# A mixture-of-experts decoder layer: router, dense quarter and routed experts in one stage

## What was changed

The two functions become one stage with no barrier between them; `experts` returns the parts that each engine runs behind its own dense work. The logits of block b and expert e are summed into row b*8+e of one PSUM tile, by a weight matrix that is zero elsewhere. A group's down product is cut into halves too, and three halves instead of two go into each search round. KEPT goes from 16 to 20, the record ring from 8 to 16, the results' buffers of the experts from 56 to 8, the gathered records' from 56 to 24, and buffers are shared.

```diff
-        KEPT = GROUPS // 2
-        FIRST_MOVE = 13
+        KEPT = 20
+        FIRST_MOVE = 16
+        RING = 16
...
+            pool.memset(w_lane[:, :], 0.0).then_inc(s_zero, 1)
+            pool.tensor_copy(w_lane[:, :].rearrange("p (b c) -> p b c", c=P + E)[:, :, 0:E],
+                             w_g[:, :].unsqueeze(1).to_broadcast([P, BLOCKS, E])).then_inc(s_spread, 1)
...
             def project(b, par):
                 pe.wait_ge(s_xTe, b + 1)
-                after(pe, s_rowe, b - 1)
-                pe.matmul(row_ps[par][0:E, :], w_g[:, :], xT[par][:, :, :].rearrange("d t c -> d (t c)"),
-                          start=True, stop=True).then_inc(s_row, 1)
-
-            def turn(b, par):
-                ...
+                pe.matmul(lane_ps[:, :, :].rearrange("p h t -> p (h t)"), w_lane[:, b * P:b * P + P],
+                          xT[par][:, :, :].rearrange("d t c -> d (t c)"),
+                          start=(b == 0), stop=(b == BLOCKS - 1)).then_inc(s_row, 1)
...
+            act.activation(lane_sb[:, :], lane_ps[:, :, :].rearrange("p h t -> p (h t)"), ACT.Copy)...
...
+            for h in range(HI):
+                mm = pe.transpose(logit_ps[0][:, h, :], lane_sb[:, h * P:h * P + P], ident)
...
             for n in range(DIGITS):
                 pe.wait_ge(s_cnt, n + 1)
                 pe.matmul(count_ps[:, 0:3], same_half[:, :], count[:, :], start=True, stop=True).then_inc(s_tot, 1)
-                if n % 2 == 0:
-                    up(n // 2 + 1)
-                else:
-                    down(n // 2)
+                for k in range(4 + 3 * n, 7 + 3 * n):
+                    dense(k)
...
             def name(n, u):
-                after(dve, s_stored[u], stored(n, u))
+                if n >= RING:
+                    dve.wait_ge(s_stored[n % RING], stored(n - RING))
...
+            (owner chain: experts_of) .then_inc(s_owner, 1)
+            named = RING
             for g in range(GROUPS):
-                until = min(PLACED, max(ROUND + g + 1, 3 * (g - FIRST_MOVE) + ROUND + 2))
+                until = min(PLACED, RING + g)
                 for n in range(named, until):
                     name(n, n % ROUND)
                 named = max(named, until)
                 add(g)
+                if g == KEPT:
+                    dve_ahead(dve)
             for n in range(named, PLACED):
                 name(n, n % ROUND)
-            (owner chain)
+            dve_experts(dve)
...
+        def sync_part(sp, first, end):
+            if first == 0:
+                for u in range(RING):
+                    sp.wait_ge(s_sca[u], 16 * (PLACED // RING))
+                sp.wait_ge(s_added, mem["kept"])
+            for n in range(first, end):
+                after(sp, s_res, n - AHEAD + 1)
+                if n >= ROUND:
+                    sp.wait_ge(s_xTe, n - ROUND + 1)
+                sp.dma_start(record[:, n % HELD, :], a["slots"][n * P:(n + 1) * P, :]).then_inc(s_gat[n % ROUND], 16)
...
             def down(n, u):
                 pe.wait_ge(s_w2, n + 1)
                 pe.wait_ge(s_gelu, n + 1)
+                if n < 2:
+                    pe.wait_ge(s_added, mem["groups"])
...
+                dve.wait_ge(s_y, n + 1)
+                if n >= ROUND:
+                    dve.wait_ge(s_sca[(n - ROUND) % RING], scattered(n - ROUND))
+                dve.scalar_tensor_tensor(out=res[:, u, :], in0=y_ps[u % 2], scalar=record[:, n % HELD, R_GATE:R_GATE + 1], ...
```

More of the change, by code:

```diff
@@ L935, in _, with feed_forward @@
             keep_final(BLOCKS - 2)
-def router(nc, a, x_all, cst, sh):
+def feed_forward(nc, a, x_all, cst, sh):
     ctx = ExitStack()
@@ L963, in router @@
         mhalf = sb("r_mhalf", [P, LAST * BLOCK])
-        xn_now = [sb(f"r_xn_now{i}", [P, BLOCK, D]) for i in range(2)]
         xn = sb("r_xn", [P, BLOCKS, BLOCK - 1, D])
+        xn_first = [sb(f"r_xn_first{i}", [P, D]) for i in range(2)]
         dense_xT = sb("dense_xT", [P, DENSE, P])
         dense_hT = [sb(f"dense_hT{i}", [P, FF // P, BLOCK * P]) for i in range(2)]
-        dense_y = sb("dense_y", [P, KEPT // E * BLOCK, E, D])
+        dense_y = sb("dense_y", [P, KEPT, BLOCK, D])
         dense_gate = sb("dense_gate", [P, DENSE, E])
         xT = [sb(f"r_xT{i}", [P, BLOCK, P]) for i in range(2)]
-        row = [sb(f"r_row{i}", [E, BLOCK * P]) for i in range(2)]
+        w_lane = sb("w_lane", [P, BLOCKS * (P + E)])
+        lane_sb = sb("lane_sb", [P, HI * P])
         logits = sb("logits", [P, TILES, E])
@@ L988, in router @@
         equal = sb("equal", [P, HI * P])
-        rank = sb("rank", [P, HI * P])
-        low = sb("low", [P, HI * P])
-        tie = sb("tie", [P, HI * P])
+        rank = flags[:, 0, :]
+        low = flags[:, 1, :]
+        tie = flags[:, 2, :]
         chosen = sb("chosen", [P, HI * P])
@@ L1024, in router @@
         packed = sb("packed", [P, ROUTED // ROUND])
-        record = [sb(f"record{i}", [P, REC]) for i in range(ROUND)]
+        record = [sb(f"record{i}", [P, REC]) for i in range(RING)]
         xT_ps = [pb(f"xT_ps{i}", [P, BLOCK, P]) for i in range(2)]
-        logit_ps = [pb(f"logit_ps{i}", [P, BLOCK, P]) for i in range(2)]
+        logit_ps = [pb(f"logit_ps{i}", [P, HI, P]) for i in range(2)]
         lane_ps = pb("lane_ps", [P, HI, P])
-        count_ps = pb("count_ps", [P, 8])
+        tail_ps = pb("tail_ps", [P, HI, P])
+        count_ps = tail_ps[:, 0, 0:8]
         rank_ps = pb("rank_ps", [P, TILES, E])
         total_ps = pb("total_ps", [P, TILES, E])
-        row_ps = [x[:, :, :].rearrange("p t e -> p (t e)") for x in (rank_ps, total_ps)]
         w1, w2 = sh["w1"], sh["w2"]
@@ L1046, in router @@
         s_dense_out = sem("r_dense_out")
+        s_owner = sem("r_owner")
         s_w = sem("r_w")
@@ L1057, in router @@
         s_row = sem("r_row")
-        s_rowe = sem("r_rowe")
+        s_sideways = sem("r_sideways")
+        s_zero = sem("r_zero")
+        s_spread = sem("r_spread")
         s_lg = sem("r_lg")
-        s_lge = sem("r_lge")
-        s_kept = sem("r_kept")
         s_moved = sem("r_moved")
         s_places = sem("r_places")
-        s_stored = [sem(f"r_stored{i}") for i in range(ROUND)]
+        s_stored = [sem(f"r_stored{i}") for i in range(RING)]
         s_sm = sem("r_sm")
@@ L1104, in _, with store_dense @@
             x_rows = x_all[:, :, :].rearrange("p (b t) d -> p b t d", t=BLOCK)
-            for q in range(DENSE // BLOCK):
+            def store_dense(q):
                 sp.wait_ge(s_added, E * (q + 1))
@@ L1108, in _ @@
                              x_rows[:, q * BLOCK:q * BLOCK + BLOCK, 0, :]).then_inc(s_dense_out, 16)
+            for q in range(DENSE // BLOCK - 1):
+                store_dense(q)
+            sync_experts(sp, 0, ROUND)
+            store_dense(DENSE // BLOCK - 1)
+            sync_experts(sp, ROUND, ROUTED)
             sp.wait_ge(s_dense_out, 16 * (DENSE // BLOCK))
@@ L1132, in store @@
                 pool.indirect_dma_start(a["slots"], bass.IndirectOffsetOnAxis(ap=place_i[:, n:n + 1].bitcast(U32), axis=0),
-                                        record[u][:, :], None).then_inc(s_stored[u], 16)
+                                        record[n % RING][:, :], None).then_inc(s_stored[n % RING], 16)
             for n in range(PLACED):
                 store(n, n % ROUND)
-            for u in range(ROUND):
-                pool.wait_ge(s_stored[u], 16 * (PLACED // ROUND))
+            pool_experts(pool)
         @block.scalar
@@ L1146, in evacuate @@
                 act.activation(xT[par][:, :, :], xT_ps[par][:, :, :], ACT.Copy).then_inc(s_xTe, 1)
[L1148 to L1168, removed]
+            for b in range(BLOCKS):
+                evacuate(b, b % 2)
+            act.wait_ge(s_row, BLOCKS)
+            act.activation(lane_sb[:, :], lane_ps[:, :, :].rearrange("p h t -> p (h t)"), ACT.Copy).then_inc(s_sideways, 1)
             act.wait_ge(s_shift, 1)
             act.activation(logits[:, :, :], logits[:, :, :], ACT.Exp).then_inc(s_exp, 1)
-            act.wait_ge(s_kept, BLOCKS)
+            act.wait_ge(s_ln, BLOCKS)
             def move(n, u):
-                after(act, s_stored[u], stored(n, u))
+                if n >= RING:
+                    act.wait_ge(s_stored[n % RING], stored(n - RING))
                 h, l = n // LO + 1, n % LO
-                act.activation(record[u][:, 0:D], x_all[:, l * HI + h, :], ACT.Copy)
-                act.activation(record[u][:, R_NORM:R_NORM + D], xn[:, l, h - 1, :], ACT.Copy).then_inc(s_moved, 1)
+                act.activation(record[n % RING][:, 0:D], x_all[:, l * HI + h, :], ACT.Copy)
+                act.activation(record[n % RING][:, R_NORM:R_NORM + D], xn[:, l, h - 1, :], ACT.Copy).then_inc(s_moved, 1)
             def gelu(g):
@@ L1192, in keep_y @@
                 act.wait_ge(s_down, g + 1)
-                act.activation(dense_y[:, q * BLOCK:q * BLOCK + BLOCK, e, :], logit_ps[g % 2][:, :, :],
```

(221 more changed lines are left out.)

142 lines of the change are left out of this document (62 added, 80 removed).

## The computation

```python
logits = xt @ Wg; probs = softmax(logits); pT = probs.T
_, top_idx = top_k(pT, T // E)                     # each expert picks 1024 tokens
sel = zeros((E, T), bool).at[arange(E)[:, None], top_idx].set(True)
masked = where(sel, pT, -inf)
tok2exp = where(sel.any(0), argmax(masked, 0), argmax(pT, 0))
weights = take_along_axis(probs, tok2exp[:, None], 1)[:, 0]
for e in range(E):
    gate = where(tok2exp == e, weights, 0.0)
    out += gate[:, None] * (gelu(xt @ W1[e]) @ W2[e])
```

## Where the time went without the edit

| | before |
|---|---|
| median of three runs | 829.32 us (828.52 to 831.67) |
| the profiled execution, its time / its span | 828.7 us / 826.9 us |
| mean granted TensorE clock | 0.964 of full speed |
| busy: TensorE, VectorE, ScalarE, GpSimd | 85%, 79%, 64%, 65% |
| router's block loop ends, search begins | 590.95 us |
| last dense addition ends | 736.5 us |
| first scatter begins | 748.20 us |

### Profiler output for the unedited kernel

The page is one execution under the profiler, slowest core; times in us unless marked ns, Lnnn a source line. Parts: engine busy times, 40 slices in busy tenths (PEclk is TensorE's granted clock), DMA queues, the critical chain, the costliest instruction groups (busy, mean ns, idle before and its releaser), DMA issues. The chain is left out here.

```text
span 826.9 us, 33966 instructions
## 1 busy us (share of the span) xinstructions
PE 703.6 (85%) x13597; PEld 522.2 (63%) x13597; DVE 649.9 (79%) x1688; ACT 529.0 (64%) x1064; POOL 537.7 (65%) x532
## 2 busy tenths in 40 slices
PE   7868999999998888899989998859677899969970
PEld 3656766766766666666766776644344576759970
DVE  6767889989988788889999998877699786346850
ACT  4656777777877677677877787636632376526740
POOL 5837888878888878788888887631000067706775
PEclk9889999999999999999999999988989999999995
DMA  8931000000000000010001030000000023329110
GB/s 228 326 108 26 2 0 0 0 0 0 0 0 18 18 17 18 17 27 17 14 14 27 16 96 20 4 2 1 0 0 1 1 100 120 117 73 346 54 45 24
DMA packets 46309, 39.17 MB, mean 47 GB/s; under 512 B 11834, under 2 KB 41988, under 8 KB 46236
## 3 DMA queue, kind: packets, MB, share of 16 engines
q1 hardware_dynamic: 42140, 28.69, 12.1%
q0 software_dynamic: 4096, 9.50, 3.4%
HBM read 20.22 MB, written 18.46 MB: 47 GB/s over the span
## 5 line engine op out<-in xcount | busy, mean ns | idle before, releaser
L901 POOL TENSOR_TENSOR logit<-logit,top 128x1024 f32<-128x1024 f32 x128 | 243.8, 1905 | 37.5 <-DVE top L745 37.3
L624 ACT ACTIVATE probT<-probT_ps 128x512 f32<-128x512 f32 x256 | 139.2, 595 | 90.1 <-PE probT_ps L466 89.3
L745 DVE TENSOR_REDUCE top<-logit 128x16 f32<-128x1024 f32 x128 | 156.0, 1218 | 3.3
L466 PE MATMUL probT_ps<-cst,logit 128*128 128x128 f32 x1024 | 140.4, 281 | 9.9 <-ACT logit L619 8.7
L466 PEld LDWEIGHTS probT_ps<-cst,logit 128*128 128x128 f32 x1024 | 111.8, 142 | 43.2 <-issue 35.4
L619 ACT ACTIVATE logit<-logit 128x1024 f32<-128x1024 f32 x128 | 135.9, 1061 | 1.2 <-POOL logit L901 1.2
L479 PEld LDWEIGHTS out_ps<-v_bd,probT 128*32 128x32 f32 x8192 | 83.5, 110 | 64.5 <-issue 47.3
L479 PE MATMUL out_ps<-v_bd,probT 128*32 128x18 f32 x8192 | 96.9, 187 | 21.6 <-issue 8.9
L1132 POOL DMA_INDIRECT slots<-record,place_i x48 | 46.6, 970 | 89.8 <-DVE record L1476 78.8
L871 POOL TENSOR_SCALAR k_bd<-k_sb,cst 128x512 f32<-128x512 f32 x128 | 86.9, 697 | 2.3 <-issue 0.9
L453 PE MATMUL score_ps<-k_bd,q_sb 32*64 32x256 f32 x2048 | 76.0, 390 | 12.4 <-issue 8.5
(11 more groups left out here) (212 smaller groups left out, 1202.3 us busy)
## 6 DMA issues: line engine op xcount, KB each, us to landing
slots<-empty SPq DMA_DIRECT2D x1, 7224.0 KB, 30.5
f_record<-slots SPq DMA_DIRECT2D x6, 1032.0 KB, 8.9
ctx_in<-in_ctx SPq DMA_DIRECT2D x16, 256.0 KB, 2.7
w<-in_L_ffn_W SPq DMA_DIRECT2D x16, 128.0 KB, 2.4
f_record<-slots SPq DMA_DIRECT2D x8, 129.0 KB, 2.3
out<-x_all SPq DMA_DIRECT2D x4, 256.0 KB, 2.3
out<-res,f_record POOLq DMA_INDIRECT x56
cst<-in_cst SPq DMA_DIRECT2D x1, 852.0 KB, 6.4
```

What stands on the lines that cost most here:

```text
L466: mm = pe.transpose(probT_ps[:, m, :], logit[2 * w + t][:, 2 * m:2 * m + 2, :], ident)
L624: act.activation(probT[t][:, 4 * half:4 * half + 4, :], probT_ps[:, 4 * half:4 * half + 4, :], ACT.Copy).then_inc(s_pTe, 1)
L745: dve.tensor_reduce(top[2 * w + t][:, :], logit[2 * w + t][:, :, :], AX.X, ALU.max).then_inc(s_top, 1)
L901: pool.tensor_tensor(logit[2 * w + t][:, :, :], logit[2 * w + t][:, :, :], top[2 * w + t][:, :].unsqueeze(2).to_broadcast([P, HEADS, SEQ]) ...
```

## Forecast, written ahead of the run

The prediction took GpSimd's 56 back-to-back scatters to set the end, so the first result's time decides. Front -6, search +1, dense tail -6 and handover +1 sum to -10 us, about 819 us, range 812 to 826.

## Measured

| | before | after |
|---|---|---|
| median of four runs on one chip | 828.92 us (826.79 to 831.67) | 815.94 us (814.05 to 816.31) |
| the profiled execution, its time / its span | 828.7 / 826.9 us | 816.31 / 814.2 us |
| mean granted TensorE clock | 0.964 | 0.957 |
| router's block loop ends, search begins | 590.95 us | 582.88 us |
| first dense addition begins / last one ends | 667.83 / 736.5 us | 659.28 / 719.13 us |

(The median of before was 829.32 us over three runs; the fourth took 826.79.)

A forecast was written before the change was run, and what follows sets the result against it.

The forecast's parts named there:

- Front of the search: Router's block loop: without row copy, turn back and second copy, a block takes 1.4 us instead of 1.88; -6 us.
- Search: Search rounds: the third half costs about 0.9 us against 0.8 us of waiting a round; +1 us in all.
- Dense tail: Dense work behind the rank products: -14.4 for 16 fewer halves, +5.4 for four additions, +3 for names and owner chain; -6 us.
- Handover: Last addition to first scatter: barrier goes, but the last record is stored after the dense work and TensorE starts cold; +1 us.
- From the first scatter to the end: GpSimd's 56 back-to-back scatters to the end of the span: 78.7 us, which nothing in the change shortens.
- the rival at 860 us: Scatter-paced stage: with eight result buffers TensorE's clock falls to half, a tile takes 2.1 us, not 1.0; given little chance.

## Review

### Why the prediction was right in its sum, and where a step was wrong

The change was forecast to bring 10 us and brought 13.0 (828.92 to 815.94), from the two places that were named, the router's loop and the search's waits. That the sum came out so near is in part luck: the stretch of the dense additions gained 3.7 us more than forecast and the router 2.1 us more, while the end of the kernel, put at no change, cost 3.7 us.

**Main cause.** 1) The router's logits are summed in one PSUM tile, so a block needs no row copy and no turn back: 1.29 us instead of 1.88, and the search begins 8.1 us earlier. With the logits by rows put back alone, a block took 1.88 us again and the kernel 823.42 us, 7.5 more than with the change. The second copy of the normalised rows, which the forecast counted among the savings here, was not put back in that run, so it did not set the block's time. 2) The third dense half in each search round fills TensorE's wait for the counts (11.0 us over 14 counts before, 0.6 over 15 after). With two halves put back alone, it took 821.13 us, 5.2 more. Together 12.7 of the 13.0 us by medians; by the ratios to the kernel before, each taken on its own chip, 6.4 + 3.9 = 10.3 of 13.6 us. The rest of the change (a wider record ring, no barrier, four more kept results) was not undone piece by piece. It has a share too: with two halves the last dense addition still ended 12.1 us earlier than in the kernel before (724.40 against 736.5), of which the earlier search explains 7.9. The other 4.2 us are spent again behind it, by a handover and an end that grew.

**Front of the search, forecast −6 us, measured −8.1.** Right mechanism, too small: a block was put at 1.4 us, from TensorE's transposes and projection, and 1.29 was measured, so 13 steady blocks give an estimated 13 x 0.59 = 7.7 us and the rest of the front another 0.4.

**Search, forecast +1 us, measured +0.4.** The search and the steps up to the expert choice are 62.9 us long before (590.95 to 653.85) and 63.3 after (582.88 to 646.19), with 57 instead of 40 halves computed ahead of the rank products (TensorE's first products behind the choice of experts). A half fits in the wait it was put into.

**Dense tail, forecast −6 us, measured −9.7: the step that failed.** The forecast had −14.4 for 16 halves fewer behind TensorE's wait for the additions, +5.4 for four more additions ahead of it, and +3 for eight more records written and the owner chain (VectorE's steps that find the expert of each routed tile) ahead of the additions. All three came at their size. TensorE's wait ends with 36 halves left at 686.12 us, where it ended with 52 left at 689.04, so 33.0 us remain to the last addition instead of 47.5 (−14.5); from the first addition to that point 26.8 us pass instead of 21.2 (+5.6); and the records and the owner chain are 3.1 us of work. What the forecast left out is the wait that this work replaced. Before, VectorE stood 3.88 us in that same place for a store to give back one of eight record buffers. With sixteen there is no such wait, and from the choice of experts to the first addition 13.1 us pass instead of 14.0, although more is done. The sixteen buffers were not undone alone, so this rests on the two traces. The reader of the trace before could have seen that idle time at 667.70 us, beside the very addition on which the term was built.

TensorE's wait for the additions, which the forecast had right, is what makes the third half small: 15 halves are 13.2 us of TensorE (15 x 0.88), but only 5.2 arrive, since the additions then hold TensorE. Two runs bear this out. Letting ScalarE's moves (its copies of rows into the record buffers) come two groups later took away a 2.7 us stall of TensorE and the half clock behind it, and the time did not change (816.49 us): TensorE waited 6.3 us for the additions instead of 1.05. Keeping 24 results instead of 20 took that wait away, and the time fell to 811.97 us, where the record stores on GpSimd (1.26 us each) take over.

**Handover, forecast +1 us, measured +0.9.** From the last addition's end to the first scatter 11.7 us before, 12.6 after. No gain from the absent barrier is to be seen here: the last record is stored behind the last addition, every gather waits for it, and TensorE waits 7.0 us for the first one. What the absent barrier alone is worth was not run.

**From the first scatter to the end, forecast 0, measured +3.7 us.** The 56 scatters take 72.3 us from the first's start to the last's end (72.2 before), as forecast. Behind the last one, the span goes on for 10.2 us instead of 6.5. The forecast took this end for fixed. It was 10.2 to 10.5 us as well in four variants of the kernel after. The kernel after ends with 16 waits of GpSimd instead of one; with 32 more of them, all already met, the end was 1.4 us longer in the trace (2.5 us by medians), so 15 explain an estimated 0.7 to 1.2 us. The other 2.5 to 3 us are not explained by any run here.

**Half clock while the scatters set the pace (the rival at 860 us) did not happen.** From 760 to 780 us TensorE was 17.4 of 20 us busy and its clock stood at 1.00, as it did from 732 us until TensorE's work ended at 793.6. The lower of its two levels, 0.50, is seen behind stops: from 662.5 to 666 us behind the one of 2.7 us, and from 725 to 730 us behind the 7.0 us wait for the first gather.

The measured terms add up: −8.1 + 0.4 − 9.7 + 0.9 + 3.7 = −12.8, against −12.7 of span.

### What to carry to other kernels

Work put into an engine's wait is worth what the next holder lets through: ask which wait that engine meets later, since here 13 us of filled wait became 5. Before adding a cost ahead of a stage, look at the idle time that already stands there, above all a ring's wait for a buffer, as a wider ring may pay for it. Here a product with eight output rows was widened with zeros to all 128 at the same time (1.02 us against 1.03) and summed over the whole loop, so that the copy and the turn back fell out of every block; a loop with such a product is worth a look.

### What the runs showed of the hardware

- The 128x8 and the 128x128 weight against the same 512 columns: 1.03 and 1.02 us.
- Back to back, GpSimd starts an indirect scatter of 128 rows every 1.29 us (0.99 busy, 0.30 issue), and an indirect store of 128 larger rows, 129 KB in all, every 1.26 us (0.96, 0.30): the size hardly shows. The DMA engines were busy 0.53 of the time from 760 to 780 us. The Trainium skill, page "Perfetto Trace Analysis", section "DMA Instruction — SWDGE (GPSIMD)", states that the profiler's end of such an instruction is the end of descriptor generation and not of the data's way; the trace agrees, as the last store of after has its record end at 720.99 and its gather begins only at 722.71.
- A wait of GpSimd that is already met costs 0.04 us by one trace (32 of them, 1.4 us of span) and 0.08 by the medians (2.5 us).
- From the last scatter's end to the end of the span 6.5 us in the kernel before, 10.2 to 10.5 in those with the joined stage and its 16 last waits. Why is in the main open.
- A stop of TensorE of 2.7 us was followed by the lower clock (four products in 3.78 us, where 1.88 is usual), as was one of 6.3 us (3.75 us for the product that otherwise took 2.02). Behind one of 1.05 us, and one of 1.36 us in the kernel before, the product took 2.02 us.
- In the stage in which GpSimd's scatters set the pace, the clock stayed at 1.00 with TensorE busy 17.4 of 20 us.
